# Quantised gated FFN: gate and up in seven block products, hidden values through DRAM, down projection as a last stage

## The edit

The pair's gate and up weights (two tiles each) and C are taken as 2 x 2 blocks: the 1024 of the contraction in two, the tokens of the half in two, the two tiles of the pair in two. With sums of blocks (`S1` to `S4` of the weights, per pair; `T1` to `T4` of C, once per half) seven block products stand for eight. Products that several outputs share are carried on in PSUM: ScalarE copies a bank into another one, in which TensorE goes on adding (`take_seed_b`, `take_seed_c`), or into SBUF (`take_e`), from where VectorE adds it (`join`). Weight sums are split into high and low as plain weights were and go through a ring of five slots. The gate is one activation (Silu) in the place of Sigmoid and a product. Hidden values are stored to a DRAM tensor, `hsp`. After both halves the down projection runs as a stage of its own, in four passes of eight PSUM banks with all of the inner dimension accumulated in them; x is added as a bank is evicted. Dequantised halves of the down weights stay in SBUF for two passes. All loops are unrolled, and the warm-up has 22 matmuls for 12.

The diff, cut to its core:

```diff
-        Ch = sb("Ch", [P, KT, HT], F32R)
-        Cl = sb("Cl", [P, KT, HT], F32R)
-        acc = sb("acc", [P, KT, HT], F32)
-        Wh = sb("Wh", [P, 2, 2 * D], F32R)
-        Wl = sb("Wl", [P, 2, 2 * D], F32R)
-        Hh = sb("Hh", [P, 2 * TN * HT], F32R)
-        Hl = sb("Hl", [P, 2 * TN * HT], F32R)
...
-        pg = pb("pg", [P, 2, 2, NT])
-        pd = pb("pd", [P, 4, NT])
...
+B11, T1, T2, B21, T3, B22, T4 = range(7)
+X_SLOTS = ((T1, T2), (T3, T4))
+BANK_A, BANK_B, BANK_C, BANK_E = (0, 4), (1, 5), (2, 6), (3, 7)
+COND_BANKS = (6, 5, 1, 2)
+DOWN_BANKS = (7, 6, 4, 0, 3, 5, 1, 2)
...
+PASSES = ((0, 0), (0, 1), (1, 1), (1, 0))
+DOWN_UNITS = 28
...
+        T = sb("T", [P, 7, 4 * D], F32R)
+        Wr = sb("Wr", [P, RING, 2 * D], F32R)
+        buf = sb("buf", [P, 5, D], F32)
         raw = sb("raw", [P, 2, D], I32)
         sz = sb("sz", [P, 2, 2, 2, P], F32)
-        rawd = sb("rawd", [P, D], I32)
-        szd = sb("szd", [P, 2, D], F32)
-        tmp = sb("tmp", [P, 2, D], F32)
-        sg = sb("sg", [P, 2, NT], F32)
-        hf = sb("hf", [P, 2, NT], F32)
+        zz = sb("zz", [P, 10, NT], F32)
+        t2f = sb("t2f", [P, 2 * D], F32)
...
+            def store_h(h, j, e):
+                no = event(h, j, e) - 1
+                if j < PAIRS:
+                    tile, n = 2 * j + (0, 1, 0, 1)[e], (0, 1, 1, 0)[e]
+                else:
+                    tile, n = (MIXED, MIXED, FULL, FULL)[e], (0, 1, 1, 0)[e]
+                rows = LASTM if tile == MIXED else P
+                sp.wait_ge(hf_done, no + 1)
+                sp.dma_start(hsp[tile, 0:rows, (h * 2 + n) * NT:(h * 2 + n + 1) * NT], hf[no % 4][0:rows, :])\
+                    .then_inc(h_out[no % 4], 16)
...
+            def load_h(t):
+                p, k = divmod(t, KS)
+                rows = h_rows(t)
+                q = PASSES[p][1] * 2 * NT
+                sp.dma_start(buf[0:rows, t % H_RAW, :], hsp[k, 0:rows, q:q + 2 * NT]).then_inc(h_in[t % H_RAW], 16)
...
+            def gate(src, e, dst, rows=P):
+                act.activation(dst[0:rows, :], src, ACT.Silu).then_inc(silu, 1)
...
+            def take_seed_b(h, j, g, name=None):
+                act.wait_ge(p_mm, last(h, name) if name else product(h, j, 0, g))
+                if j > 0:
+                    act.wait_ge(joined, h * (PAIRS * 4 + 2) + j * 4)
+                else:
+                    act.wait_ge(c_lo, (h + 1) * HALF_UNITS)
+                copy(ps[:, BANK_B[g], :], ps[:, BANK_A[g], :], seed_b)
+            def take_seed_c(h, j, g, name=None):
+                act.wait_ge(p_mm, last(h, name) if name else product(h, j, 2, g))
+                if j > 0:
+                    act.wait_ge(hf_done, event(h, j - 1, 3))
+                copy(ps[:, BANK_C[g], :], ps[:, BANK_B[g], :], seed_c)
+            def take_e(h, j, g, name=None):
+                act.wait_ge(p_mm, last(h, name) if name else product(h, j, 1, g))
+                if j > 0:
+                    act.wait_ge(joined, h * (PAIRS * 4 + 2) + j * 4)
+                copy(es[g], ps[:, BANK_E[g], :], e_copied)
...
+            def t_tile(h, m, dst, minus):
+                q0, q1 = (m % MB) * NT, (m % MB + 1) * NT
+                dve.scalar_tensor_tensor(dst, ps[:, COND_BANKS[m % 4], :], bcol[:, m:m + 1], f(t_part(minus, 0, q0, q1)),
+                                         op0=ALU.add, op1=ALU.subtract).then_inc(t_half, 1)
+                dve.wait_ge(t_half, h * 12 + m + 1)
+                dve.tensor_tensor(dst, dst, f(t_part(minus, 1, q0, q1)), ALU.subtract).then_inc(t_made, 1)
...
+            def dequantise(v, codes, high, dst, zeros, scales, shape):
+                q = dst.bitcast(I32)
+                if high:
+                    dve.tensor_scalar(q, codes, 4, 15, ALU.arith_shift_right, ALU.bitwise_and).then_inc(unpacked, 1)
+                else:
+                    dve.tensor_scalar(q, codes, 15, None, ALU.bitwise_and).then_inc(unpacked, 1)
+                dve.wait_ge(unpacked, v + 1)
+                dve.tensor_tensor(shape(dst), shape(q), zeros, ALU.subtract).then_inc(centered, 1)
+                dve.wait_ge(centered, v + 1)
+                dve.tensor_tensor(shape(dst), shape(dst), scales, ALU.mult).then_inc(scaled, 1)
...
+            def weights(h, j, which):
+                a, c, d, e, f5 = roles(j)
+                t, high = ((0, True), (1, True), (1, False), (0, False))[which]
+                dve.wait_ge(gu_in[t], (h * (PAIRS + 1) + j + 1) * 32)
+                if which == 3:
+                    dve.wait_ge(o_lo, op_no(h, j, A11))
+                zeros, scales = (sz[:, t, z, :, :].unsqueeze(2).broadcast_to([P, 2, MB, P]) for z in range(2))
+                dequantise(h * (PAIRS * 4 + 4) + j * 4 + which, raw[:, t, :], high, buf[:, (a, c, d, a)[which], :],
+                           zeros, scales, by_tile)
...
+            def combine(h, j, i, dst, one, op, other):
+                dve.tensor_tensor(dst, one, other, op).then_inc(summed, 1)
+            def sums(h, j):
+                a, c, d, e, f5 = (buf[:, r, :] for r in roles(j))
+                v = h * (PAIRS * 4 + 4) + j * 4
+                dve.wait_ge(scaled, v + 3)
+                combine(h, j, S1, e, c, ALU.add, d)
+                dve.wait_ge(summed, v + 1)
+                combine(h, j, S2, f5, e, ALU.subtract, a)
+                combine(h, j, S3, c, a, ALU.subtract, c)
+            def sum_s4(h, j):
+                a, c, d, e, f5 = (buf[:, r, :] for r in roles(j))
+                dve.wait_ge(scaled, h * (PAIRS * 4 + 4) + j * 4 + 4)
+                dve.wait_ge(o_lo, op_no(h, j, A12))
+                combine(h, j, S4, a, a, ALU.subtract, f5)
...
+            def low_op(h, j, i):
+                a, c, d, e, f5 = roles(j)
+                dve.wait_ge(o_hi, op_no(h, j, i))
+                if j < PAIRS:
+                    s = OP_SLOT[(j * OPS + i) % RING]
+                    src = {A11: a, S1: e, S2: f5, A12: a, S3: c, S4: a, A22: d}[i]
+                    low(ring(s, 1, 0, D), buf[:, src, :], ring(s, 0, 0, D), o_lo)
...
+            def join(h, j, e):
+                for g in range(2):
+                    dve.wait_ge(p_mm, product(h, j, 3 + e, g))
+                    if e == 1:
+                        dve.wait_ge(e_copied, h * (PAIRS * 2 + 1) + j * 2 + g + 1)
+                    elif g == 0:
+                        dve.wait_ge(silu, event(h, j, 1))
+                    else:
+                        dve.wait_ge(hf_done, event(h, j, 1))
+                    bank = (BANK_C, BANK_B)[e - 1][g]
+                    dve.tensor_tensor(tt[g], ps[:, bank, :], es[g], ALU.add).then_inc(joined, 1)
...
+            def evict(p, bi):
+                dve.wait_ge(d_mm, p * 8 + bi + 1)
+                if bi % 4 == 0:
+                    dve.wait_ge(xr_in[bi // 4], (p + 1) * 16)
+                dve.tensor_tensor(zz[:, bi, :], zz[:, bi, :], ps[:, DOWN_BANKS[bi], :], ALU.add).then_inc(evicted, 1)
...
+                        weights(h, j + 1, 1)
+                        low_op(h, j, 6)
+                        weights(h, j + 1, 2)
+                        sums(h, j + 1)
+                        low_op(h, j + 1, 0)
+                        hidden_psum(h, j, 0, BANK_A[1], 3)
+                        low_op(h, j + 1, 1)
+                        weights(h, j + 1, 3)
+                        join(h, j, 1)
+                        low_op(h, j + 1, 2)
+                        hidden_joined(h, j, 1)
+                        join(h, j, 2)
+                        low_op(h, j + 1, 3)
+                        hidden_joined(h, j, 2)
+                        sum_s4(h, j + 1)
+                    else:
+                        last_weights(h, 2)
...
-                def project(j, t, n, g):
-                    o = pg[:, n, g, :]
-                    for k in range(KT):
-                        if g == 0 and n == 0 and k % MB == 0:
-                            pe.wait_ge(gu_split, half * 2 * GU + j * 8 + t * 4 + (k // MB + 1) * 2)
-                        wh, wl = (w[:, t, g * D + k * P:g * D + (k + 1) * P] for w in (Wh, Wl))
-                        cs = slice(n * NT, (n + 1) * NT)
-                        pe.matmul(o, wh, Ch[:, k, cs], start=(k == 0), stop=False)
-                        pe.matmul(o, wh, Cl[:, k, cs], start=False, stop=False)
-                        last = pe.matmul(o, wl, Ch[:, k, cs], start=False, stop=(k == KT - 1))
-                    return last
...
-                def down(j, terms):
-                    for n in range(TN):
-                        pe.wait_ge(h_split, half * GU + j * 4 + 3 + n + CR)
-                        if n == 0:
-                            pe.wait_ge(wd_split, half * 2 * NPAIR + j * 2 + 2 + CR)
-                        for m in range(KT):
-                            i = n * KT + m
-                            pe.wait_ge(added, half * DH + j * DN + i - 3 + CR)
-                            for a, (w, h, tile) in enumerate(terms):
-                                lo = TN * HT + tile * D + m * P
```

(185 more changed lines are left out.)

1296 lines of the change are left out of this document (723 added, 573 removed).

## What the kernel has to compute

```python
def cond(x, slot, W, b, lora_As, lora_Bs):           # x (8, 256, 1024)
    base_out = jnp.einsum('bti,oi->bto', x, W) + b
    lora_h = jnp.einsum('bti,bir->btr', x, lora_As[slot])         # rank 16
    return base_out + jnp.einsum('btr,bro->bto', lora_h, lora_Bs[slot]) * 2.0

def ffn(c, ...):                                     # hidden 1024, inter 2752
    Wg, Wu, Wd = dequantize(gate), dequantize(up), dequantize(down)
    # two nibbles of a byte, (w - zero) * scale in groups of 64
    g = jnp.einsum('bsh,ih->bsi', c, Wg)
    u = jnp.einsum('bsh,ih->bsi', c, Wu)
    h = jax.nn.silu(g) * u
    return jnp.einsum('bsi,hi->bsh', h, Wd)

out = x + ffn(cond(x, ...))
```

## Where the time went without the edit

| | kernel before |
|---|---|
| time, median of 3 | 1650.98 us |
| profiled execution, span | 1653.0 us |
| TensorE (PE) busy | 1622.4 us, 98% of the span, 7180 matmuls |
| VectorE (DVE) busy | 1064.7 us, 64% |
| ScalarE (ACT) busy | 331.0 us, 20% |
| chain that ended last | PE 93%, DMA 3%, DVE 1% |
| DMA | 118.31 MB, mean 72 GB/s |
| granted TensorE clock, mean | 0.991 |

### One profiled run, no edit

One profiled execution on the slowest core, in us unless ns is written; L12 is line 12 of the kernel. 1 busy time (PEld: TensorE's weight loads), 2 busy tenths in 40 slices (PEclk: granted clock), 3 DMA queues, 4 the chain that ended last, 5 costly groups with the idle time before them and its releaser, 6 DMA issues.

```text
span 1653.0 us, 19587 instructions
## 1 busy us (share of the span) xinstructions
PE 1622.4 (98%) x7180; PEld 1342.0 (81%) x7180; DVE 1064.7 (64%) x1247; ACT 331.0 (20%) x424; POOL 13.1 (1%) x22
## 2 busy tenths in 40 slices
PE   7999999999999999999899999999999999999997
PEld 5888888888888888888678888888888888888885
DVE  3458676676666766766544686666766766767645
ACT  3422112121111121111134221111121111211101
POOL 0000000000000000000000000000000000000001
PEclk8999999999999999999999999999999999999998
DMA  7364112021021210210363721121111220211113
GB/s 210 114 155 132 39 57 57 19 76 50 26 57 44 51 57 33 62 38 24 127 225 115 196 85 45 31 57 48 47 57 34 61 56 20 70 41 41 38 38 127
DMA packets 35302, 118.31 MB, mean 72 GB/s; under 512 B 3792, under 2 KB 4816, under 8 KB 32208
## 3 DMA queue, kind: packets, MB, share of 16 engines
q1 hardware_dynamic: 32976, 109.59, 22.6%
q0 software_dynamic: 2304, 8.39, 1.3%
HBM read 109.58 MB, written 8.39 MB: 71 GB/s over the span
## 4 chain that ended last, share of the span: by engine, by line
PE 93%; DMA 3%; DVE 1%; SPq 1%; issue 1%; ACT 0%; POOL 0%; DVEq 0%; POOLq 0%; ACTq 0%
PE pd L848 29%; PE pg L821 18%; PE pg L822 18%; PE pg L823 18%; PE pd L755 3%; PE pd L756 3%; PE pd L757 3%; DMA szd<-dsz 2%; SPq L261 1%; PE pd L745 0%; ACT Hh L336 0%; DMA szd<-loraB 0%; DVE Hl L486 0%; DVE tmp L515 0%; DVE tmp L520 0%
## 5 line engine op out<-in xcount | busy, mean ns | idle before, releaser
L821 PE MATMUL pg<-Ch,Wh 128*128 128x512 f32 x1376 | 537.9, 391 | 10.8 <-DVE Hl L486 10.8
L822 PE MATMUL pg<-Cl,Wh 128*128 128x512 f32 x1376 | 537.4, 391 | 0.0
L823 PE MATMUL pg<-Ch,Wl 128*128 128x512 f32 x1376 | 537.2, 390 | 0.0
L821 PEld LDWEIGHTS pg<-Ch,Wh 128*128 128x128 f32 x1376 | 259.7, 189 | 65.7 <-DVE Hl L486 11.7
L642 DVE TENSOR_TENSOR acc<-acc,pd 128x512 f32<-128x512 f32 x352 | 239.8, 684 | 100.3 <-PE pd L848 100.0
L823 PEld LDWEIGHTS pg<-Ch,Wl 128*128 128x128 f32 x1376 | 259.6, 189 | 54.2
L822 PEld LDWEIGHTS pg<-Cl,Wh 128*128 128x128 f32 x1376 | 259.7, 189 | 54.0
L848 PE MATMUL pd<-Hh,Hl 128*128 128x512 f32 x704 | 273.9, 389 | 0.0
L848 PE MATMUL pd<-Hh 128*128 128x512 f32 x704 | 273.9, 389 | 0.0
L848 PE MATMUL pd<-Hl,Hh 128*128 128x512 f32 x672 | 261.4, 389 | 0.0
L629 DVE TENSOR_TENSOR hf<-pg,sg 128x512 f32<-128x512 f32 x84 | 58.1, 692 | 202.1 <-PE pg L823 199.1
(11 more groups left out here) (66 smaller groups left out, 1040.4 us busy)
## 6 DMA issues: line engine op xcount, KB each, us to landing
szd<-dsz SPq DMA_DIRECT2D x24, 1024.0 KB
raw<-guq SPq DMA_DIRECT2D x44, 512.0 KB, 4.3
rawd<-dq SPq DMA_DIRECT2D x24, 512.0 KB
sz<-gusz SPq DMA_DIRECT2D x44, 256.0 KB, 7.2
raw<-wT SPq DMA_DIRECT2D x21, 512.0 KB, 3.3
acc<-xT SPq DMA_DIRECT2D x4, 2048.0 KB, 32.2
outT<-acc POOLq DMA_DIRECT2D x16, 512.0 KB, 5.0
tmp<-xT SPq DMA_DIRECT2D x9, 512.0 KB, 5.6
```

The source lines that it names most:

```text
L821: pe.matmul(o, wh, Ch[:, k, cs], start=(k == 0), stop=False)
L822: pe.matmul(o, wh, Cl[:, k, cs], start=False, stop=False)
L823: last = pe.matmul(o, wl, Ch[:, k, cs], start=False, stop=(k == KT - 1))
```

## Expected

The prediction took TensorE to bound the kernel: from 1651 us, 504 fewer matmuls take 114 us off and 7 us net are added for waits, giving 1544 us, 8 in 10 between 1530 and 1575.

## On the chip

Change in run time: -1.6%.

The changed kernel takes 1624.98 us (median of 4 runs, 1623.88 to 1627.78), against 1650.05 us for the kernel before in the same comparison: a ratio of 0.9839 with a 95% interval of 0.9818 to 0.986. That is 25 us less, where 107 us less had been forecast.

The account below looks back on a forecast made before the run.

Parts of the forecast that it names:

- 107 us less: Whole kernel: the forecast saving, from a predicted time of 1544 us.
- The gain itself: Gate and up: 252 fewer matmuls per half, 504 in all, at 0.2265 us each, so 114 us go.
- 31.5 us of a pair: Gate and up pairs: VectorE's work about 31.5 us against 38 us of TensorE, so VectorE 83% busy.
- the 7 us allowed for the turns between stages: First pairs, turn to down projection and starts of halves: 7 us net added for late operands and waits.
- some 12 us: First pair of a half: four differences of C add some 12 us to VectorE's work.
- may come late: First pair of a half: operands may come late; covered only within the 7 us net.
- a few us: Turn from gate/up to down: may wait a few us for hidden values from DRAM, 512 KB a step.
- about 4 us of 5.4: Down projection: VectorE needs about 4 us per 5.4 us step.
- waits of 10.8 us: Start of a half: present waits of 4.4 and 10.8 us probably stay in part.
- The stated strongest way to be wrong: Every pair loses 7 us if the ordered VectorE and ScalarE chain cannot keep up: 1677 us; slower, chance 0.04.

## Afterwards

### Why the prediction was wrong

**The gain itself was right.** The forecast said that 504 matmuls fewer, at 0.2265 us each, take 114 us off. In the stages where TensorE is fed they did: a pair takes 38.08 us for 168 matmuls, with no idle, in 18 of 20 pairs, and the copies, sums and joins that seven products need cost nothing there. VectorE, forecast at 31.5 us of a pair, did 269.27 us in nine, 29.9 each.

**The step that failed is the 7 us allowed for the turns between stages.** They cost 87 us more than in the kernel before (121 us above their matmuls for 34), so 25 us of the forecast 107 were left. The main cause is that TensorE is not fed at two of them. In the first pair of each half, 61.6 us for 38 and 47 us over both, it is held up by VectorE's backlog, the work that VectorE still has to do when the stage begins: with the backlog made smaller or its order changed, the kernel took some 18 us less (by the ratios to the kernel before, here and below). At the turn to the down projection it is held up by the loads of zeros and scales for the down weights: with these cut down, the kernel took some 24 us less. Together that is about half of the 81 us by which the forecast was missed (an estimate that adds the two; no kernel had both), and the other half is not shown by a trial.

**The first cause is VectorE's backlog in the first pair.** The forecast saw it ("some 12 us" of differences of C on top, operands that "may come late") but gave it no term of its own within the 7 us. To take up such work VectorE needs idle time, and from 136.6 to 184.5 us it had none: when the condition stage ends it still has operands of the first pair to make, then come the differences T3 and T4, the next pair's weights and sums, all in strict order, and the `join` that the seventh product waits for stands at the end of that, at 177.4 us. With that join alone moved ahead of the sums, no work saved, the first pairs took 53.5 and 53.2 us and the kernel 1609.8 us (ratio to the kernel before 0.9733, for 0.9839 with the change as made). With most of T3 and T4 left out, 8.7 us of VectorE's work in each, they took 52.1 and 52.2 us and the kernel 1607.6 us (0.9729). So both the amount and the order are shown, for 8 to 9.5 of the 23.5 us that each first pair lost. Of the 23.5, some 5 us were no waiting, but matmuls that took longer, at a lower granted clock (mean 0.86).

**The longest wait, moved alone, gave nothing.** In each first pair TensorE waited 10.4 us for a bank copy of ScalarE, held up behind the rounding of T3 in ScalarE's own order, and 6 us for the join. With the copies put first, the kernel took 1628.7 us, no better, and the wait for the join grew to 14.3 us. With the join moved instead, the wait for the copy stayed, at 8.9 and 10.4 us, and was nearly all that was left. The Trainium skill's page "PSUM — Partial Sum Buffer" says under "Engine vs sequencer instructions" that the queues of ScalarE, VectorE and GpSimd are strict FIFO; both moves of an instruction in an order agree with it.

**The second cause is the turn to the down projection, for which "a few us" were allowed.** The last products of the second half and the first pass lost 6.9 and 25.7 us. The forecast costed VectorE's work in a step, about 4 us of 5.4, and the size of the hidden values, 512 KB, but not the other loads in the same queue: zeros and scales, 512 KB for a pair of tiles. In the kernel before, 24 such loads of 1024 KB were spread from 99 to 1592 us; here, 24 lie between 1080 and 1334 us. With 16 KB loaded in the place of each, the two stages lost 0.0 and 9.5 us and the kernel took 1600.2 us (ratio 0.9691); hidden values landed in 3.7 us for 12.7. Changes of order gave less or nothing: the low parts of hidden values ahead of the weights gained 4.3 us at the entry and lost 12.8 later (1631.9 us); other places in SyncE's order for two loads gained 13 and lost 8 (1619.2 us).

**A row was misread.** The forecast took waits of 10.8 us in the kernel before for waits at the start of a half, of which a part would stay. They lay at the ends of the two pair loops, 5.7 us between 800 and 834 us and 5.1 us before 1619.6; the pairs at the start of the loops waited for nothing.

**The stated strongest way to be wrong did not come about.** No pair after the first lost anything, where the forecast feared 7 us in each.

**What stays open.** The condition stages lost 29.7 us for 13.0. In them TensorE waited 16.2 us for low parts of weights by VectorE, whose busy time there rose from 98.3 to 128.9 us; no kernel tried what that is worth. The remainder of the first half lost 8.5: the trace has ScalarE waiting 11.2 us for x, ahead of a bank copy that TensorE then waited 6.1 us for, but this was not tried. No kernel had the earlier join and the earlier copies together, so what is left of a first pair without both was not measured. Whether the zeros and scales hold the queue by their bytes or by the engines they run on was not separated: the loads of 16 KB came in four rows too.

### What to carry to other kernels

A cheaper inner loop pays only in the stretches where it runs: count the engines' work separately for the first and the last turn of every loop, with what comes in from the stage before. Here VectorE, busy 79% of the steady loop, had no room in the first turn. When a chain has several waits, the longest need not be the one to move first: read a trial that removes one by where the wait went. When a stage is gathered out of a loop, its loads are gathered too; cost every load in its queue, small-looking broadcasts among them.

### What the runs showed of the hardware

While a load of zeros and scales (four rows broadcast over 128 partitions) was under way, there were stretches with the DMA engines a quarter busy. Three stretches in the first pass of the changed kernel (columns as in the windows above; the last two are DMA share and GB/s):

```profile
1215.00:1216.00 1.00, 1.00 (x6) 0.84 (x5) 0.00 (x0) 0.00 (x0) 0.00 (x0) 1.00 0.26 104
1216.00:1217.00 1.00, 1.00 (x6) 0.81 (x5) 0.00 (x0) 0.00 (x0) 0.00 (x0) 1.00 0.25 100
...
1203.00:1204.00 1.00, 1.00 (x6) 0.84 (x5) 0.97 (x2) 0.00 (x0) 0.00 (x0) 1.00 1.01 299
```

In the first two, such a load, issued at 1209.7, had not landed yet. At a share of 0.25 about 100 GB/s were moved, at a share of 1.01 it was 299. By 100 GB/s, as an estimate, a load of 512 KB holds those engines for some 5 us. The Trainium skill's page "DMA: Bandwidth & Descriptors", under "Rules for kernel authors", states that a copy whose outermost dimension is below 16, such as a leading broadcast, is confined to at most that many of the 16 engines. Four rows stand outermost here, and the share of 0.25 agrees.

The 10.4 us wait of TensorE also slowed what came after it. Right behind it, in the changed kernel, the granted clock was 0.50, the lower level of 1.2 GHz, and 7 matmuls are counted in 2.96 us, some 0.42 us each; from 153 us on it was at the full level again (windows, PEclk third from the end):

```profile
148.54:151.50 2.96, 2.96 (x7) 2.38 (x8) 2.89 (x4) 1.31 (x2) 0.00 (x0) 0.50 0.00 0
153.00:160.00 7.00, 7.00 (x33) 5.79 (x32) 6.93 (x7) 3.94 (x6) 0.00 (x0) 1.00 0.00 0
```
